# A fused attention and FFN kernel: first mixing done tile by tile, and the first set's operand work reordered

**Trace summary.** How to read it: one execution, slowest core, us unless ns; L and a number is a source line. 1 busy time by engine, 2 the same in 40 slices (tenths; PEclk the granted TensorE clock), 3 DMA queues, 4 the chain that set the end, 5 groups by cost and what they waited for, 6 DMA issues and landing times.

```text
span 2444.5 us, 41402 instructions
## 1 busy us (share of the span) xinstructions
PE 2387.1 (98%) x16350; PEld 2002.0 (82%) x16350; DVE 1424.1 (58%) x2034; ACT 1125.1 (46%) x1913; POOL 726.2 (30%) x785
## 2 busy tenths in 40 slices
PE   6999999999999999999999999999999899999998
PEld 5888888888888887788878888888887788888887
DVE  4555555556555557655555556565555555565558
ACT  4545455555455455645454555554454322222223
POOL 5223233323323222323232333233234421111111
PEclk9999999999999999999999999999999999999999
DMA  3211111111111112211111111111114222221122
GB/s 131 82 43 55 46 52 49 46 55 38 55 58 54 46 63 98 80 46 55 37 55 46 55 46 47 55 38 56 64 38 147 67 68 59 56 58 52 52 69 78
DMA packets 98216, 146.39 MB, mean 60 GB/s; under 512 B 6768, under 2 KB 76272, under 8 KB 97136
## 3 DMA queue, kind: packets, MB, share of 16 engines
q1 hardware_dynamic: 90096, 119.93, 15.0%
q0 software_dynamic: 7936, 23.86, 3.3%
HBM read 135.38 MB, written 8.39 MB: 59 GB/s over the span
## 4 chain that ended last, share of the span: by engine, by line
PE 52%; DVE 5%; ACT 2%; issue 2%; DMA 0%; POOL 0%; DVEq 0%; ACTq 0%; POOLq 0%
PE bank L373 16%; PE bank L375 15%; PE bank L374 15%; PE bank L728 2%; DVE s_lo L1319 1%; PE bank L714 1%; PE bank L842 1%; PE bank L960 1%; PE bank L958 1%; DVE t L1368 0%; ACT snap L1014 0%; DVE tg L1346 0%; PE bank L940 0%; DVE vt L1346 0%; PE bank L815 0%
## 5 line engine op out<-in xcount | busy, mean ns | idle before, releaser
L373 PE MATMUL bank<-t_hi,s_hi 128*128 128x512 f32 x1330 | 540.9, 407 | 19.2 <-DVE tg L1346 6.8
L375 PE MATMUL bank<-t_hi,s_lo 128*128 128x512 f32 x1330 | 521.9, 392 | 0.0
L374 PE MATMUL bank<-t_lo,s_hi 128*128 128x512 f32 x1330 | 521.2, 392 | 0.0
L1014 ACT ACTIVATE snap<-bank 128x512 f32<-128x512 f32 x381 | 227.3, 597 | 310.6 <-PE bank L375 310.5
L1319 DVE TENSOR_TENSOR s_lo<-raw,s_hi 128x512 fp32r<-128x512 f32 x381 | 323.6, 860 | 73.4 <-ACT s_hi L996 72.4
L1386 DVE TENSOR_TENSOR acc<-acc,bank 128x512 f32<-128x512 f32 x240 | 164.8, 687 | 281.6 <-PE bank L375 281.3
L519 POOL TENSOR_TENSOR sq_acc<-sq_acc,sq 128x512 f32<-128x512 f32 x124 | 166.3, 1341 | 544.3 <-ACT sq L1034 544.3
L373 PEld LDWEIGHTS bank<-t_hi,s_hi 128*128 128x128 f32 x1330 | 250.6, 188 | 91.2 <-issue 22.2
L503 POOL TENSOR_TENSOR raw<-raw 128x256 f32<-128x256 f32 x127 | 101.2, 796 | 679.5 <-DMA raw<-set_w_dram 679.5
L375 PEld LDWEIGHTS bank<-t_hi,s_lo 128*128 128x128 f32 x1330 | 250.4, 188 | 54.3
L374 PEld LDWEIGHTS bank<-t_lo,s_hi 128*128 128x128 f32 x1330 | 250.9, 189 | 45.6 <-issue 0.2
(11 more groups left out here) (147 smaller groups left out, 4374.6 us busy)
## 6 DMA issues: line engine op xcount, KB each, us to landing
raw<-set_w_dram SPq DMA_DIRECT2D x127, 512.0 KB, 3.9
raw_o<-out_w_dram SPq DMA_DIRECT2D x32, 512.0 KB, 4.5
fraw<-ffn_w_dram SPq DMA_DIRECT2D x33, 256.0 KB, 2.7
mb<-misc_dram SPq DMA_DIRECT2D x32, 129.0 KB, 4.2
acc<-x_tok_dram SPq DMA_DIRECT2D x4, 1024.0 KB, 5.9
xst<-x_t_dram SPq DMA_DIRECT2D x4, 1024.0 KB, 11.7
out_dram<-res SPq DMA_DIRECT2D x16, 256.0 KB, 2.0
h_spill_dram<-hst SPq DMA_DIRECT2D x4, 512.0 KB, 4.6
```

What stands on the lines that cost most here:

```text
L373: pe.matmul(dst, w_h, x_h, start=first, stop=False, skip_group_check=open_bank)
L374: pe.matmul(dst, w_h, x_l, start=False, stop=False, skip_group_check=open_bank)
L375: return pe.matmul(dst, w_l, x_h, start=False, stop=last, skip_group_check=open_bank)
L1014: act.activation(snap[:, i, :], bank_of(n, "bcb"[i])[:, :], ACT.Copy).then_inc(snapped, 1)
```

**Timings so far.**

| what | value |
|---|---|
| time, median of 3 | 2447.32 us (2446.82 to 2447.43) |
| profiled execution's own time | 2446.27 us |
| its span in the profile | 2444.5 us |
| TensorE matmul busy | 2387.1 us (98%) |
| TensorE weight loads busy (overlapping) | 2002.0 us (82%) |
| VectorE busy | 1424.1 us (58%) |
| ScalarE busy | 1125.1 us (46%) |
| GpSimd busy | 726.2 us (30%) |

**Reference program.**

```python
def _L0_cond_ref(x, weights, condition):
    W = weights[condition]
    return jnp.einsum('bct,bcd->bdt', x, W)

def _L0_attn_ref(hidden_states, qkv_w, out_w, gate_w, norm_w):
    qkv = jax.nn.silu(hidden_states @ qkv_w.T)
    ...
    gate = jax.nn.sigmoid(hidden_states @ gate_w.T)
    return gate * normed @ out_w.T

x = x + _L0_attn_ref(_L0_cond_ref(x, L0_cond_weights, itok_B_0_15), L0_attn_qkv_w, ...)
x = x + _L0_ffn_ref(_L0_cond2_ref(x, ..., itok_B_2_6, 0), L0_ffn_weight_real, L0_ffn_bias)
```

**Patch.** Every gather of the first half gets a semaphore of its own. VectorE (`mixing_tile`), ScalarE (`mixing_more`) and TensorE (`mix_tile`) go through the first half tile by tile, each tile's four matmuls going to the four banks of its chunk, and ScalarE copies a bank when its chunk's last tile is in. The loads of the weights for sets 1 and 2 wait for the fifth gather instead of all eight. The queues of ScalarE and VectorE for the first set are reordered: the right sum comes first, and the splits of set 1's three groups and of set 2's first group move ahead of the later right sides. The second half's mixes move from sets 1 and 2 to sets 2 and 3, and the copies of their weights into the VectorE work of sets 1 and 2. The split of the first output weights and the computation of the rank rows move to the end of set 3; the load of set 5's weights goes ahead of the spill stores. VectorE clears `alpha` at the start, and ScalarE applies a dummy Silu to it before all else.

```diff
@@ -89,6 +89,11 @@
 def col(n, w=P):
 
     return slice(n * w, (n + 1) * w)
+
+
+def gathered(t):
+
+    return t if t < TILES // 2 else TILES // 2 + t // TPC - CPH
 
 
 def left_count(w):
@@ -297,7 +302,8 @@
 
 
         ld_small, ld_late = sem("ld_small"), sem("ld_late")
-        ld_gath = [sem(f"ld_gath{c}") for c in range(NC)]
+        ld_gath = [sem(f"ld_gath{t}") for t in range(TILES // 2)] + [sem("ld_gath_c2"), sem("ld_gath_c3")]
+        warm = sem("warm")
         ld_x = [sem(f"ld_x{h}") for h in range(4)]
         ld_raw = [sem(f"ld_raw{p}") for p in range(2)]
         ld_wo = sem("ld_wo")
@@ -404,7 +410,7 @@
             load_x(0, 0)
             load_x(0, 1)
             sp.dma_start(raw_first, set_w[0]).then_inc(ld_first, 16)
-            sp.wait_ge(ld_gath[1], 16 * TPC)
+            sp.wait_ge(ld_gath[TPC], 16)
             load_raw(1)
             load_raw(2)
             sp.dma_start(ridx[:, :], rank_idx).then_inc(ld_late, 16)
@@ -419,10 +425,10 @@
             sp.wait_ge(p_done, 7)
             load_wo(0)
             load_raw(4)
+            load_raw(5)
             sp.wait_ge(mix_out, 4 * KH)
             for b in range(4):
                 sp.dma_start(h_spill[b], hst[:, 2 * b:2 * b + 2, :]).then_inc(h_stored, 16)
-            load_raw(5)
             for w in range(6, NSETS):
                 if w % 8 == 3 and w > 8:
                     load_wo(w // 8 * 2)
@@ -493,7 +499,7 @@
                 for t in range(c * TPC, (c + 1) * TPC):
                     pool.indirect_dma_start(gath[:, t, :], None, cond_w,
                                             bass.IndirectOffsetOnAxis(ap=gidx[:, t:t + 1], axis=0)
-                                            ).then_inc(ld_gath[c], 16)
+                                            ).then_inc(ld_gath[gathered(t)], 16)
 
             def sums(w):
                 r = raw[:, w % 2]
@@ -638,13 +644,22 @@
 
         @block.tensor
         def _(pe):
+            def mix_tile(t):
+
+                pe.wait_ge(ld_x[t // TPC], 16)
+                pe.wait_ge(mixw_done, 2 * t + 2)
+                pe.wait_ge(mixw_more, 2 * t + 2)
+                for k in range(KH):
+                    mm = pe.matmul(banks[(KH * (t // TPC) + k + 4) % 8][:, col(t % TPC)], x_tiles[:, t, col(k)],
+                                   mixw[:, t, :], start=True, stop=True)
+                    if t % TPC == TPC - 1:
+                        mm.then_inc(mix_done, 1)
+
             def mix(i, dst):
 
                 c, k = MIXED[i % 8][0] + CPH * (i // 8), MIXED[i % 8][1]
                 pe.wait_ge(ld_x[c], 16)
-                pe.wait_ge(mixw_done, [2, 4, 8, 12][c])
-                if c < CPH:
-                    pe.wait_ge(mixw_more, 2 * c + 2)
+                pe.wait_ge(mixw_done, TILES + 4 * (c - CPH + 1))
                 if i == 8:
                     pe.wait_ge(formed, 4)
                 for t in range(TPC):
@@ -760,8 +775,8 @@
                     score(h, 0)
                 if outs and 0 <= j - outs_from(n) < KH:
                     project_out(*outs, j - outs_from(n))
-                if n in (V0, V1) and j < KH:
-                    i = 8 + KH * (n - V0) + j
+                if n in (V1, Q0) and j < KH:
+                    i = 8 + KH * (n - V1) + j
                     pe.wait_ge(mix_out, max(i - 1, 8))
                     mix(i, bank_out[i % 2])
                 if h is not None and j == P2:
@@ -843,8 +858,8 @@
                                        accs[g // 4][:, k, col(g % 4, GT)], start=(k == 0), stop=(k == KH - 1))
                 mm.then_inc(rank_done, 1)
 
-            for i in range(8):
-                mix(i, banks[(i + 4) % 8])
+            for t in range(TILES // 2):
+                mix_tile(t)
             first_sums(0, 0, 0, 1)
             first_sums(1, 1, 0, 1)
             first_sums(2, 0, 1, 1)
@@ -1051,14 +1066,13 @@
                 act.wait_ge(p_done, [1, 2, 3, 7][i])
                 act.activation(at, banks[4 + i][:, :], ACT.Tanh, scale=0.5).then_inc(formed, 1)
 
-            def mixing_more(c):
-
-                ts = slice(c * TPC, (c + 1) * TPC)
+            def mixing_more(t):
+
                 act.wait_ge(mixw_zero, 1)
-                act.wait_ge(ld_gath[c], 16 * TPC)
+                act.wait_ge(ld_gath[t], 16)
                 for b in range(2, 4):
                     rows = slice(SEQ * b, SEQ * (b + 1))
-                    act.activation(mixw[rows, ts, rows], gath[rows, ts, :], ACT.Copy).then_inc(mixw_more, 1)
+                    act.activation(mixw[rows, t, rows], gath[rows, t, :], ACT.Copy).then_inc(mixw_more, 1)
 
             def root(half):
 
@@ -1072,8 +1086,8 @@
                         left_hi(n + w, g)
 
             def mixed_out(n, i):
-                if n in (V0, V1):
-                    i += 8 + KH * (n - V0)
+                if n in (V1, Q0):
+                    i += 8 + KH * (n - V1)
                     mix_copy(i, bank_out[i % 2], hst[:, i - 8, :])
 
             def first_set():
@@ -1081,24 +1095,33 @@
                 def mixed(i):
                     mix_copy(i, banks[(i + 4) % 8], mixed_at[i // 2][:, i % 2, :])
 
-                mixing_more(0)
-                mixing_more(1)
-                for i in range(4):
-                    mixed(i)
+                act.wait_ge(warm, 1)
+                act.activation(alpha[:, :], alpha[:, :], ACT.Silu)
+                for t in range(TPC + 1):
+                    mixing_more(t)
+                mixed(0)
+                mixed(1)
+                mixing_more(TPC + 1)
+                mixed(2)
+                mixed(3)
+                mixing_more(TPC + 2)
+                mixing_more(TPC + 3)
+                mixed(4)
+                mixed(5)
                 right_hi(0, P1)
-                for i in range(4, 8):
-                    mixed(i)
+                mixed(6)
+                mixed(7)
+                left_hi(1, 0)
                 right_hi(0, P5)
-                left_hi(1, 0)
+                left_hi(1, 1)
+                left_hi(1, 2)
+                left_hi(2, 0)
                 right_hi(0, P6)
                 right_hi(0, P2)
-                left_hi(1, 1)
+                form_first(0)
                 right_hi(0, P7)
                 right_hi(0, P3)
-                form_first(0)
-                left_hi(1, 2)
                 right_hi(0, P4)
-                left_hi(2, 0)
                 for i in range(1, 4):
                     form_first(i)
 
@@ -1123,7 +1146,7 @@
                 mixed_out(n, 1)
                 if n != SETS:
                     prepare(n, "b")
-                if n % 8 == Q0:
+                if n % 8 == Q0 and n > Q0:
                     out_hi(n // 8 * 2)
                 if n % 8 == G01 and n % SETS:
                     out_hi(n // 8 * 2 - 1)
@@ -1148,6 +1171,8 @@
                 prepare(n, "e")
                 form(n, 2)
                 form(n, 3)
+                if n == Q0:
+                    out_hi(0)
 
             def tail(half):
 
@@ -1283,16 +1308,24 @@
         @block.vector
         def _(dve):
 
+            dve.memset(alpha[:, :], 0.0).then_inc(warm, 1)
             dve.wait_ge(ld_small, 32)
             dve.tensor_scalar(gidx[:, :], cidx[:, :], float(SEQ), const[:, 0:1], ALU.mult, ALU.add
                               ).then_inc(idx_done, 1)
             dve.memset(mixw[:, :, :], 0.0).then_inc(mixw_zero, 1)
 
-            def mixing_weights(c, parts):
+            def mixing_tile(t):
+
+                dve.wait_ge(ld_gath[t], 16)
+                for b in range(2):
+                    rows = slice(SEQ * b, SEQ * (b + 1))
+                    dve.tensor_copy(mixw[rows, t, rows], gath[rows, t, :]).then_inc(mixw_done, 1)
+
+            def mixing_weights(c):
 
                 ts = slice(c * TPC, (c + 1) * TPC)
-                dve.wait_ge(ld_gath[c], 16 * TPC)
-                for b in range(parts):
+                dve.wait_ge(ld_gath[gathered(c * TPC)], 16 * TPC)
+                for b in range(P // SEQ):
                     rows = slice(SEQ * b, SEQ * (b + 1))
                     dve.tensor_copy(mixw[rows, ts, rows], gath[rows, ts, :]).then_inc(mixw_done, 1)
 
@@ -1421,21 +1454,31 @@
                     add_out(*outs_at(n), after - outs_from(n))
 
             def first_set():
+                right_sum(0, 0)
                 right_lo(0, P1)
-                right_sum(0, 0)
+                left_lo(1, 0)
                 right_lo(0, P5)
-                left_lo(1, 0)
+                left_lo(1, 1)
+                left_lo(1, 2)
+                left_lo(2, 0)
                 right_sum(0, 1)
                 right_lo(0, P6)
                 right_lo(0, P2)
-                left_lo(1, 1)
                 right_sum(0, 2)
                 right_lo(0, P7)
+                right_sum(0, 3)
                 right_lo(0, P3)
-                right_sum(0, 3)
-                left_lo(1, 2)
                 right_lo(0, P4)
-                left_lo(2, 0)
+
+            def rank_rows():
+
```

(25 more changed lines are left out.)

**After the run.** Run time stayed within half a per cent, down by 0.29%.

The changed kernel takes 2440.13 us (median of 9 runs, 2439.38 to 2441.94) against 2447.28 us for the kernel before, measured beside it (2445.91 to 2447.91): a ratio of 0.9971 with a 95% interval of 0.9963 to 0.998, 7.15 us or 0.29% faster. The profiled execution has a span of 2437.7 us, 6.8 us less than before; TensorE is busy for 98% of it as before.

What follows compares the result with a forecast made beforehand. TensorE's waits in the first 60 us were taken as the bound: 48.6 - 2.1 - 40.2 = 6.3 us gained, 3.5 us if the clock falls, weighted 4.3 us, giving 2443.0 us, range 2440.0 to 2445.6.

Steps and rivals of the forecast that it cites:

- time won in the first 60 us would reach the end: Whole trace: the change acts in the first 60 us; TensorE hardly idles later, so the gain should last to the end.
- the first two products of set 1 need no longer wait for VectorE's last split: Set 1 on TensorE: products one and two follow the first sums at once, to about 34.3 us.
- mixing by tiles would end near 17.8 us: First half's mixing: one tile remains after the last gather near 15.0 us, so it ends near 17.8 instead of 21.9 us.
- The rival that mixing in single tiles would run at half clock: Start: mixing with gaps ends as late as before, later mixes hold up set 3; about 2449 us, slower given 0.07.
- the chain of VectorE and ScalarE that leads to the first snapshot: Set 1: their alternation starts at the first right sum, about 18.5 us, and reaches the snapshot at 40.2 us.
- the third product waits for the snapshot: Set 1 on TensorE: the third product needs the first snapshot, estimated at 40.2 us; before, it began at 48.6 us.
- The lost clock: Behind set 1's third product: after nearly 6 us idle, clock 0.5 for 5.6 us, about 2.8 us of lost work.
- The sum: Lead at set 1's third product: 48.6 - 2.1 (two mixes now later) - 40.2 = 6.3 us, before any lost clock.
- the 3.5 us that the forecast had for a fallen clock: Gain from the start if TensorE's clock falls behind the third product: 3.5 us, against 6.3 us if it does not.
- the very 4.3 us of the forecast: Gain from the start: 4.3 us, weighted between 3.5 us with a fallen clock and 6.3 us without.
- The outcome called likelier, within 0.2%: Whole kernel: time within 0.2% of the kernel before, chance 0.55; faster by over 0.2% had 0.38, slower 0.07.

**Why the prediction was right in its range, and where its steps failed.**

The main cause of the 7.15 us is twofold, and only one half was foreseen.

- About 4 us are won at the very end, in code that the change does not touch. There VectorE masks the last quarter of the down ranks (it multiplies `td` by a constant), and GpSimd forms four low parts by subtraction. Before, the mask was still at work when GpSimd began, was held until the four had ended, and took 6.02 us instead of 0.69; TensorE idled 2.6 us for it and then ran part of the way at half clock. The changed kernel reaches this place with the two engines 0.25 us further apart, and the mask is over before GpSimd starts. Adding one wait to the kernel before, so that GpSimd starts behind the mask, took 4.1 us off it (2447.89 to 2443.80 us; 3.1 us in the stretch of the trace around the mask, 22.1 to 19.0 us); the same wait in the changed kernel took nothing off (2440.06 us). In both kernels GpSimd began directly behind the issue of its last gather; why this came 0.25 us later relative to VectorE was not tried and stays open. The prediction said nothing of this place: it held that time won in the first 60 us would reach the end, and looked for nothing else there.
- 3.7 us are won at the start (2443.80 against 2440.06 us, both with that wait). The new order of the operand work is the larger part: put alone into the kernel before it took off 2.3 us. Mixing tile by tile with the earlier loads, put in alone, took off nothing by the medians (2444.22 us); in its trace set 1's first product still waited for the last split in VectorE's queue. The two together give the remaining 1.4 us, which is no more than the spread of single executions.

Measured apart, the two parts add up to 7.8 us instead of 7.15; the executions of one kernel spread over 2 to 5 us, and the traces give 3.1 us for the end.

Step by step, where a mark is of a single trace:

- That the first two products of set 1 need no longer wait for VectorE's last split, and fill TensorE's idle time, was right: they began at 33.99 us, as soon as the first sums had been issued.
- That mixing by tiles would end near 17.8 us was wrong: the first sums, which follow the mixing, began at 20.66 us. The step counted only the last gather, at 15.0 us as before, and one tile. In fact the last gather came later, since the weight loads now go ahead of it: VectorE copied the eighth tile's weights at 18.11 us. TensorE's first matmuls ran 0.21 us apart instead of 0.11 until about 14.5 us, and ScalarE's copy of the sixth tile's weights stood behind two bank copies that waited for them. With the weight loads put back behind the gathers, VectorE had the eighth tile at 14.62 us and the first sums still began at 21.00 us, so the loads alone were not what held it up. The rival that mixing in single tiles would run at half clock was thus partly right; but the mixing of the kernel before also began at this pace, until 16.3 us, and the later mixes held up nothing.
- So the chain of VectorE and ScalarE that leads to the first snapshot (ScalarE's copy of a product's bank) began at 21.30 us, not at 18.5. It still delivered the snapshot at 40.95 us, close to the forecast 40.2, because it took 19.7 us and not the 21.7 of the forecast. One reason shows in the traces: with the earlier loads GpSimd's sums end sooner, and three splits of VectorE took 2.15 us; with the order alone and late loads they took 3.21 us. That it came so close is in part luck: in the trace of the changed kernel with the extra wait at the end, whose start has the same code, the chain took 20.8 us and the snapshot came at 42.37 us.
- That the third product waits for the snapshot was wrong: it also needs the low part of set 2's second group of left weights, which VectorE began at 40.66 us, and it started at 41.97 us.
- The lost clock was put at 2.8 us or nothing. In the stretch from 41.4 to 47 us the granted clock was 0.70 on average instead of 0.50 before, so the loss was about 1.7 us (0.30 of 5.6 us).
- The sum left out a gain in set 3. At its first matmul the changed kernel led by 6.9 us (64.35 against 71.28 us) with four mixes more to make, which cost 0.88 us each: 3.4 us net, close to the 3.5 us that the forecast had for a fallen clock. The other 0.9 us of the 4.3 at the first scores come from set 3 itself, where TensorE's short pauses before, 0.96 us in all, are gone. They are gone in every trace with the new order, so they go with it; what in it removes them was not tried alone (the split of the first output weights, which the change moves out of the middle of this set, is one candidate).
- The errors cancelled: the trace of the changed kernel leads by 4.3 us at the first scores, the very 4.3 us of the forecast, and by 3.7 us at the down ranks. The outcome called likelier, within 0.2%, is what the start alone would have given; the kernel came out 0.29% faster. Only the 4 us at the end, which no step foresaw, took the measured time to the lower edge of the range, 0.13 us inside it: that it still lies in the range is luck.

**What to carry to other kernels.**

Follow the lead of a change through the whole trace, by the first start of the same groups in both kernels: a gain that appears where nothing was changed is another cause and needs its own run. Look in the trace of a tuned kernel for single rows far above their group's median (6.02 us in a group of 0.69), above all where VectorE and GpSimd both read from SBUF; one wait that orders them may be worth as much as a reordered start. And an earlier producer pays only if the consumer's queue takes its result in that order: here the order alone won 2.3 us, the earlier mixing alone nothing by the medians.

**What the runs showed of the hardware.**

A VectorE operation with both inputs in SBUF, begun 0.53 us ahead of four GpSimd subtractions that also read SBUF, was held until all four had ended (6.02 us instead of 0.69), while VectorE's additions with one input in PSUM kept their 0.69 us beside the same four subtractions. The Trainium skill, in "SBUF — State Buffer", section "Who interferes with whom", says that a VectorE instruction with two SBUF inputs contends with a GpSimd instruction that reads SBUF, and one with at most one SBUF input (outside VectorE's two-port modes) does not: the traces agree, with these numbers. The same page of the Trainium skill, in section "SBUF: two separate sides", says that whichever of the two starts first holds the shared ports for its whole instruction, and the other blocks; here the one with the earlier recorded start was the one held, and over four instructions in a row.

TensorE's clock column reads 1.00 up to 41.4 us in the changed kernel. But its first matmuls, at 10.1 us with no work ahead of them, started 0.21 us apart (4 or 5 in each half microsecond), and from about 14.5 us on 0.11 us apart (6 or 7):

```profile
13.50:14.00 0.50, 0.50 (x4) 1.00 0.72 231
14.00:14.50 0.50, 0.50 (x4) 1.00 0.79 272
14.50:15.00 0.50, 0.50 (x6) 1.00 1.07 379
15.00:15.50 0.50, 0.50 (x7) 1.00 1.10 389
```

These rows are of the changed kernel, TensorE alone: stretch, its length, busy us (matmuls), PEclk, DMA share, GB/s. The kernel before shows which levels these are. Its mixing matmuls started 0.21 us apart at a granted clock of 0.50 (1.2 GHz) and 0.11 us apart at 1.00 (2.4 GHz):

```profile
44.10:45.60 1.50, 1.48 (x7) 0.50 0.01 3
47.80:48.60 0.80, 0.80 (x8) 1.00 0.00 0
```

So the first matmuls ran at half clock in both kernels. The traces hold no clock record ahead of 14.64 us (changed) and 16.33 us (before), just where the spacing changes, and the column shows 1.00 where no record is. The clock shown at the start of a trace is thus not always the one at work; the spacing of the matmuls is the better witness.
